# Adjacency rows in transfers of a whole, a half or a third of a tile, by the stage of the kernel

## What was changed

Rows of a tile go in one transfer for tiles 0 to 8 (32 KiB a partition), in two halves for tiles 9 to 23 and 43 to 47, and in thirds for tiles 24 to 42; the last tile's second half goes in five pieces (1024, 1024, 1024, 704, 320 columns). The first nine tiles use a ring of three slots: the row buffer (now 8208 columns) and chunk slots 20 to 27 and 28 to 35. Tiles 9 to 23 use the two halves of the row buffer and chunk slots 32 to 35. From tile 43 on the ring is two places of four chunk slots each and the two halves of the row buffer. Chunks of the early steps are kept out of the slots so used. The DRAM tensor of the rows has each transfer contiguous and no padding, and the sums of a tile lie behind the constant 1e-8, so that two of three fills go.

```diff
@@ module level
-THIRDS = (2736, 2736, 2720)
-THIRD_FIRST = (0, 2736, 5472)
-END_WIDTHS = (512, 512, 336)
-PIECE = THIRDS[0] // 2
-ROW_SLOTS = 6
+ROW_FLOATS = 8208
+THIRDS, HALF_ROWS = (2736, 2736, 2720), (4096, 4096)
+ROW_THIRDS = ((0, 2736), (2736, 2736), (5472, 2736))
+ROW_HALVES = ((0, 4096), (4096, 4096))
+WHOLE_UNTIL, EARLY_UNTIL, LATE_WIDE_FROM = 9, 24, 43
+EARLY_AT = {("early", 0, 0): range(32, 36), ("early", 1, 0): range(20, 28), ("early", 2, 0): range(28, 36)}
+EARLY_WHOLES = (("early", 1, 0), ("early", 2, 0))
+WIDE_SLOTS = 2
+WIDE = 4
+END_WIDTHS = (512, 512, 512, 352, 160)
...
-    _widths = [_w // 2 for _w in THIRDS for _ in range(2)]
+    _spans = (N,) if _n < WHOLE_UNTIL else THIRDS if EARLY_UNTIL <= _n < LATE_WIDE_FROM else HALF_ROWS
+    _widths = [_w // 2 for _w in _spans for _ in range(2)]
     if _n == OTHERS - 1:
-        _widths[4:] = [_w for _w in END_WIDTHS for _ in range(2)]
+        _widths[2:] = [_w for _w in END_WIDTHS for _ in range(2)]
...
+EARLY, MIDDLE, WIDE_ROWS = "early", "row", "wide"
+ROW_SLOT = (ring(0, WHOLE_UNTIL, [(MIDDLE, 0, N), *EARLY_WHOLES])
+            + ring(WHOLE_UNTIL, EARLY_UNTIL, [(MIDDLE, *half) for half in ROW_HALVES] + [(EARLY, 0, 0)])
+            + ring(EARLY_UNTIL, LATE_WIDE_FROM, [(MIDDLE, *third) for third in ROW_THIRDS]))
+ROW_SLOT += ring(LATE_WIDE_FROM, OTHERS - 1, [(WIDE_ROWS, i, 0) for i in range(WIDE_SLOTS)] + [(MIDDLE, *half) for half in ROW_HALVES])
...
@@ in_slots
+        banned = {s for rows, slots in EARLY_AT.items() for s in slots if i < len(CHUNKS) and CHUNKS[i][0] < (
+            EARLY_UNTIL if rows == (EARLY, 0, 0) else WHOLE_UNTIL) + 0.5}
         if i == len(CHUNKS):
             for _ in range(WIDE_SLOTS):
-                first = min(range(AT_SLOTS - 2), key=lambda s: max(last[held[b]] for b in range(s, s + 3)))
+                first = min(range(AT_SLOTS - WIDE + 1), key=lambda s: max(last[held[b]] for b in range(s, s + WIDE)))
...
@@ load_rows (SyncE)
-                source = rows[n, third, :, first - THIRD_FIRST[third]:first - THIRD_FIRST[third] + 2 * width]
-                sp.dma_start(row_slot(q)[:, 0:2 * width], source).then_inc(row_loaded[s], 16)
+                source = rows[ROWS_AT[q // 2]:ROWS_AT[q // 2] + T * width].rearrange("(p c) -> p c", p=T)
+                sp.dma_start(row_slot(q)[:, 0:width], source).then_inc(row_loaded[s], 16)
...
@@ wait_for_slot
+            early = [p for p, s in enumerate(ROW_SLOT) if s in EARLY_AT and at_slot[0] in EARLY_AT[s]]
+            if before is None and early:
+                last = early[-1]
+                for _, _, _, by, count in LOADS[2 * last:2 * last + 2]:
+                    engine.wait_ge(summed[by], count)
...
@@ GpSimd
-            nc.gpsimd.memset(sums[:, :, 0:MOST_SUMS], 0.0).then_inc(sums_filled, 1)
-            nc.gpsimd.memset(sums[:, :, MOST_SUMS:MOST_SUMS + 1], DEG_EPS).then_inc(sums_filled, 1)
+            nc.gpsimd.memset(sums[:, :, 0:1], DEG_EPS).then_inc(sums_filled, 1)
```

More of the change, by code:

```diff
@@ L31 @@
 OWN_PAIRS = OWN_TILES // 2
-THIRDS = (2736, 2736, 2720)
-THIRD_FIRST = (0, 2736, 5472)
-END_WIDTHS = (512, 512, 336)
-PIECE = THIRDS[0] // 2
-ROW_SLOTS = 6
+ROW_FLOATS = 8208
+AT_FLOATS = 1024
+THIRDS, HALF_ROWS = (2736, 2736, 2720), (4096, 4096)
[7 more added lines that the diff above has]
+END_WIDTHS = (512, 512, 512, 352, 160)
 LOADS, LOADS_OF, LOAD_STEP = [], [], []
@@ L56, with ring, shares_floats @@
 END_FROM = len(LOADS) - 2 * len(END_WIDTHS)
[L59 to L71, removed]
+ROWS_AT = [T * (N * LOADS[2 * p][0] + LOADS[2 * p][1]) for p in range(len(LOADS) // 2)]
+def ring(first_tile, before_tile, slots):
+    return [slots[i % len(slots)] for i in range((min(LOADS_OF[before_tile][0], END_FROM) - LOADS_OF[first_tile][0]) // 2)]
+EARLY, MIDDLE, WIDE_ROWS = "early", "row", "wide"
[3 more added lines that the diff above has]
+ROW_SLOT += ring(LATE_WIDE_FROM, OTHERS - 1, [(WIDE_ROWS, i, 0) for i in range(WIDE_SLOTS)] + [(MIDDLE, *half) for half in ROW_HALVES])
+ROW_SLOT += [(WIDE_ROWS, 0, 0), (WIDE_ROWS, 1, 0), (MIDDLE, 0, 4096), (MIDDLE, 4096, 4096)][len(ROW_SLOT[LOADS_OF[LATE_WIDE_FROM][0] // 2:]) % 4:][:1]
+ROW_SLOTS = sorted(set(ROW_SLOT))
+def shares_floats(a, b):
+    if a[0] != b[0]:
+        return False
+    if a[0] == MIDDLE:
+        return a[1] < b[1] + b[2] and b[1] < a[1] + a[2]
+    return a == b or a[0] == EARLY and not set(EARLY_AT[a]).isdisjoint(EARLY_AT[b])
+ROW_BEFORE = [max((b for b in range(p) if shares_floats(ROW_SLOT[b], ROW_SLOT[p])), default=None) for p in range(END_FROM // 2)]
+ROW_USE = [sum(ROW_SLOT[b] == ROW_SLOT[p] for b in range(p + 1)) for p in range(END_FROM // 2)]
+assert len(ROW_SLOT) == END_FROM // 2
 SUM_SLOTS = 4
-MOST_SUMS = len(LOADS_OF[-1])
+MOST_SUMS = max(len(loads) for loads in LOADS_OF)
 SUMS_BEGIN = {LOADS_OF[n][e]: n - SUM_SLOTS + 1 for n in range(SUM_SLOTS, OTHERS) for e in range(2)}
@@ L211, in in_slots @@
     for i, _ in enumerate(last):
+        banned = {s for rows, slots in EARLY_AT.items() for s in slots if i < len(CHUNKS) and CHUNKS[i][0] < (
+            EARLY_UNTIL if rows == (EARLY, 0, 0) else WHOLE_UNTIL) + 0.5}
         if i == len(CHUNKS):
             for _ in range(WIDE_SLOTS):
-                first = min(range(AT_SLOTS - 2), key=lambda s: max(last[held[b]] for b in range(s, s + 3)))
-                wide.append([(s, None, held[s]) for s in range(first, first + 3)])
-                held.update({s: len(last) - 1 for s in range(first, first + 3)})
+                first = min(range(AT_SLOTS - WIDE + 1), key=lambda s: max(last[held[b]] for b in range(s, s + WIDE)))
+                wide.append([(s, None, held[s]) for s in range(first, first + WIDE)])
+                held.update({s: len(last) - 1 for s in range(first, first + WIDE)})
         if i in JOINED:
@@ L219, in in_slots @@
         elif i + 1 in JOINED:
-            take(min(range(AT_SLOTS - 1), key=lambda s: (max(free_at(s), free_at(s + 1)), s % 2)), i)
+            take(min((s for s in range(AT_SLOTS - 1) if not {s, s + 1} & banned),
+                     key=lambda s: (max(free_at(s), free_at(s + 1)), s % 2)), i)
         elif SUM_SLOT not in held and i >= first_in_sum_slot and last[i] < NEVER:
@@ L223, in in_slots @@
         else:
-            take(min((s for s in range(AT_SLOTS + 1) if s < AT_SLOTS or (s in held and last[i] < NEVER)), key=free_at), i)
+            take(min((s for s in range(AT_SLOTS + 1) if s not in banned and (s < AT_SLOTS or (s in held and last[i] < NEVER))),
+                     key=free_at), i)
     return out, wide
@@ L296, in build_program @@
     nc = bass.Bass("TRN2", target_bir_lowering=False)
-    rows = nc.dram_tensor("rows", [OTHERS, len(THIRDS), T, 2 * PIECE], F32, kind="ExternalInput").ap()
+    rows = nc.dram_tensor("rows", [OTHERS * T * N], F32, kind="ExternalInput").ap()
     turned = nc.dram_tensor("turned", [len(CHUNKS), T, 2 * BANK], F32, kind="ExternalInput").ap()
@@ L311, in sem @@
             return ctx.enter_context(nc.semaphore(name))
-        row_sb = sb("row_sb", [T, ROW_SLOTS, PIECE])
+        row_sb = sb("row_sb", [T, ROW_FLOATS])
         at = sb("at", [T, AT_SLOTS, 2 * BANK])
@@ L360, in build_program @@
                for h in range(HALVES)]
-        row_loaded = [sem(f"row_loaded{s}") for s in range(ROW_SLOTS // 2 + WIDE_SLOTS)]
+        row_loaded = {s: sem(f"row_loaded_{s[0]}{s[1]}_{s[2]}") for s in ROW_SLOTS}
         end_loaded = [sem(f"end_loaded{i}") for i in range(len(END_WIDTHS))]
@@ L408, in build_program @@
         at_sum_filled = sem("at_sum_filled")
-        SUMS_FILLS = 3
+        SUMS_FILLS = 2
         FILLS = 1
@@ L421, in row_slot @@
         def row_slot(q):
[L422 to L426, removed]
+            kind, at_float, width = ROW_SLOT[q // 2]
+            if kind == MIDDLE:
+                return row_sb[:, at_float:at_float + width]
+            first = EARLY_AT[ROW_SLOT[q // 2]][0] if kind == EARLY else WIDE_SLOT[at_float][0][0]
+            slots = len(EARLY_AT[ROW_SLOT[q // 2]]) if kind == EARLY else WIDE
+            return at[:, first:first + slots, :].rearrange("p s c -> p (s c)")
         def row_sum(q):
@@ L430, in row_sum @@
             at_column = q - LOADS_OF[n][0]
-            return sums[:, n % SUM_SLOTS, at_column:at_column + 1]
+            return sums[:, n % SUM_SLOTS, at_column + 1:at_column + 2]
         def wait_for_chunk(engine, c):
@@ L463, in load_rows @@
             def load_rows(q):
-                n, first, width, _, _ = LOADS[q]
+                width = 2 * LOADS[q][2]
+                source = rows[ROWS_AT[q // 2]:ROWS_AT[q // 2] + T * width].rearrange("(p c) -> p c", p=T)
                 if q >= END_FROM:
@@ L468, in load_rows @@
                     wait_for_slot(sp, END_SLOT[i])
-                    source = rows[n, len(THIRDS) - 1, :, first - THIRD_FIRST[-1]:first - THIRD_FIRST[-1] + 2 * width]
-                    sp.dma_start(slot(END_SLOT[i])[:, 0:2 * width], source).then_inc(end_loaded[i], 16)
```

(22 more changed lines are left out.)

## What the kernel has to compute

```python
def gnn(x, adj, W, b):
    deg = adj.sum(axis=1)
    dis = (deg + 1e-8) ** (-0.5)
    a_norm = dis[:, None] * adj * dis[None, :]
    return (a_norm @ x) @ W.T + b

h = jnp.maximum(_layernorm(x, axis=-1), 0.0)     # x is [8192, 256], adj is [8192, 8192], float32
x = x + gnn(h, adj, L0_gnn_W, L0_gnn_b)
```

## Baseline

| what | value |
|---|---|
| time, median of 3 | 689.82 us (688.93 to 690.56) |
| profiled execution, its own time | 689.44 us |
| its span, slowest core (core 5) | 688.0 us |
| working cores 1, 3, 5, 7 | 686.4 to 688.0 us, mean granted TensorE clock 0.883 to 0.890 |
| TensorE busy | 514.5 us (75%) |
| GpSimd busy | 392.3 us (57%) |
| VectorE busy | 342.8 us (50%) |
| ScalarE busy | 242.0 us (35%) |
| DMA moved | 282.09 MB in 41,222 packets, mean 410 GB/s |

### Its profile

One profiled execution on the slowest core, in us unless ns is written; L12 is line 12 of the kernel. 1 busy time (PEld: TensorE's weight loads), 2 busy tenths in 40 slices (PEclk: granted clock), 3 DMA queues, 4 the chain that ended last, 5 costly groups with the idle time before them and its releaser, 6 DMA issues.

```text
span 688.0 us, 6376 instructions; the slowest of 8 cores (666.4 to 688.0 us)
## 1 busy us (share of the span) xinstructions
PE 514.5 (75%) x1272; PEld 257.8 (37%) x1272; DVE 342.8 (50%) x488; ACT 242.0 (35%) x370; POOL 392.3 (57%) x385
## 2 busy tenths in 40 slices
PE   0567657654525597967767685799789999999997
PEld 0323213222212233422222232344335546566886
DVE  3745545432543364454444644655446554654655
ACT  2434334222212243333232323441233333444551
POOL 2643633778999955456665676628888574100005
PEclk9888898887866699988977898999989999999999
DMA  8999999999999999999999999999999999999996
GB/s 323 412 398 425 426 423 424 422 422 418 421 420 417 425 411 423 426 421 418 424 425 420 422 414 411 401 403 423 420 418 425 417 417 385 383 423 422 423 417 234
DMA packets 41222, 282.09 MB, mean 410 GB/s; under 512 B 4576, under 2 KB 4704, under 8 KB 18912
## 3 DMA queue, kind: packets, MB, share of 16 engines
q1 hardware_dynamic: 37584, 275.14, 96.4%
q10 hardware_dynamic: 3600, 6.56, 2.5%
HBM read 279.58 MB, written 2.10 MB: 409 GB/s over the span
## 4 chain that ended last, share of the span: by engine, by line
DMA 65%; PE 15%; DVE 8%; POOL 7%; issue 3%; ACT 1%; POOLq 1%; SPq 1%; ACTq 0%; DVEq 0%
DMA row_sb<-rows 49%; PE acc L538 15%; DVE sums L676 7%; DMA at<-rows 6%; POOL at_sum L795 6%; DMA at<-turned 5%; DMA at<-x_own 3%; DMA xs<-x_others 1%; POOLq L851 0%; ACT row_sb L608 0%; POOL at L801 0%; DVE xs L701 0%; POOL dis_own L822 0%; ACT hd_own L638 0%; ACTq L456 0%
## 5 line engine op out<-in xcount | busy, mean ns | idle before, releaser
L538 PE MATMUL acc<-at,xs 128*128 128x512 f32 (+1 forms) x752 | 358.0, 636 | 151.5 <-ACT xs L614 151.4
L795 POOL TENSOR_TENSOR at_sum<-at_sum,at 128x512 f32<-128x512 f32 (+1 forms) x282 | 324.9, 1152 | 141.0 <-DMA at<-turned 109.8
L676 DVE TENSOR_REDUCE sums<-row_sb 128x1 f32<-128x1368 f32 (+1 forms) x135 | 212.5, 1574 | 280.3 <-DMA row_sb<-rows 279.9
L538 PEld LDWEIGHTS acc<-at,xs 128*128 128x128 f32 x752 | 158.5, 215 | 346.6 <-issue 343.9
L608 ACT ACTIVATE row_sb<-row_sb 128x1368 f32<-128x1368 f32 (+1 forms) x135 | 180.7, 1338 | 284.4 <-DMA row_sb<-rows 284.0
L538 PE MATMUL acc<-at,hd_own 128*128 128x512 f32 (+1 forms) x280 | 106.3, 531 | 0.4 <-ACT hd_own L638 0.4
L805 POOL TENSOR_TENSOR dis<-dis,mhalf 128x1 f32<-128x1 f32 x48 | 26.4, 550 | 105.6 <-DVE dis L681 105.6
L538 PEld LDWEIGHTS acc<-at,hd_own 128*128 128x128 f32 x280 | 53.1, 190 | 52.4 <-issue 50.5
L614 ACT ACTIVATE xs<-xs,dis 128x256 f32<-128x256 f32 x44 | 22.3, 508 | 108.6 <-POOL dis L805 108.6
L701 DVE TENSOR_SCALAR xs<-xs,mv,rstd 128x256 f32<-128x256 f32 x48 | 33.0, 695 | 2.2 <-POOL rstd L811 2.1
L811 POOL TENSOR_TENSOR rstd<-vare,mhalf 128x2 f32<-128x2 f32 x24 | 17.0, 707 | 23.0 <-DVE vare L696 23.0
(11 more groups left out here) (42 smaller groups left out, 127.7 us busy)
## 6 DMA issues: line engine op xcount, KB each, us to landing
row_sb<-rows SPq DMA_DIRECT2D x90, 1368.0 KB, 11.8
row_sb<-rows SPq DMA_DIRECT2D x45, 1360.0 KB, 12.7
at<-turned SPq DMA_DIRECT2D x64, 512.0 KB, 14.3
at<-turned SPq DMA_DIRECT2D x31, 1024.0 KB, 12.8
at<-rows SPq DMA_DIRECT2D x6, 1368.0 KB, 14.7
xs<-x_others ACTq DMA_DIRECT2D x24, 256.0 KB, 8.0
at<-rows SPq DMA_DIRECT2D x2, 1360.0 KB, 14.7
hd_own<-x_own SPq DMA_DIRECT2D x4, 512.0 KB, 12.6
```

The source lines that it names most:

```text
L538: last = pe.matmul(acc[h][a][:, at_column:at_column + T * CHUNKS[c][5]], scaled[:, h * T:(h + 1) * T], chunk_tile(c, j), start=(k == FIRST ...
L676: nc.vector.tensor_reduce(row_sum(q), row_piece(q), AX_X, ALU.add).then_inc(dve_summed, 1)
L795: nc.gpsimd.tensor_tensor(columns, columns, chunk_tile(c, j), ALU.add).then_inc(chunk_added, 1)
```

## Timing with the edit

About level: a run takes 0.36% less time than it did.

The changed kernel takes 687.80 us (median of 11 runs, 686.54 to 688.26) against 690.19 us for the kernel before (median of 11, 688.76 to 692.32): ratio 0.9964, 95% interval 0.9955 to 0.9972, so 2.4 us faster.

What follows compares the result with a forecast made beforehand. Bound by full DMA engines and TensorE's gapless backlog from 501.7 us, two chains ending within half a microsecond; packets -1.9, start -2, tail -0.2, tile 42 +1 sum to -3.1 us: 686.8 us, range 683.5 to 691.0.

Steps and rivals of the forecast that it cites:

- What bounds the kernel: Whole kernel: DMA engines full, TensorE gapless from 501.7 us; a microsecond won in the stream before then moves both chains.
- Packets, 1.9 us at 6 ns each: Row loads, nearly all before tile 24: 110 transfers for 146, 5,184 packets fewer at about 6 ns, 1.9 us won.
- The start, 2 us for more bytes in flight: Slices one and three: slow with only three thirds in flight; whole tiles in three slots should win 2 us.
- The tail's 0.2 us: End of the kernel: the last reduce covers 160 columns for 336, 0.2 us won.
- Tile 42 left in the narrow ring, +1 us: Rows at 560 to 600 us: tile 42 stays in the three-slot ring, costing the stream some 1 us.
- Early degrees up to 3 us later: Early tiles: degrees up to 3 us later after their last byte, reduce of 4096 columns for 1368; TensorE has room.
- The path to slower: SyncE's in-order queue: chunk loads blocked by barred slots and long reduces starve it by 5 us or so: 694 us; slower 0.16.
- The sum, 3.1 us: Whole kernel: -1.9 - 2 - 0.2 + 1 = -3.1 us, about 686.8 us; faster by over 0.2% 0.60.

## Afterwards

### Why the prediction was right, and where its terms were not

The main cause of the 2.4 us is that tiles 0 to 8 travel whole, 32 KiB a partition in one packet for three of 10.9 KB. With those tiles whole and the rings and cuts of all others as before, the kernel took 687.56 us (ratio 0.9974, 0.9960 to 0.9989); with those tiles alone back in thirds it took 689.61 us (ratio 1.0001), as long as the kernel before. That packet size is at work, and not more bytes in flight, shows in two further runs: thirds with the same 96 KiB a partition in flight took 689.25 us (ratio 1.0001), and the same transfers written in packets of 8 KiB took 693.03 us (ratio 1.0047).

**What bounds the kernel: right, with a leak at the end.** The prediction had the DMA stream full up to some 500 us and TensorE without a gap from there to its last matmul (the trace of the kernel before has one short wait of 0.42 us at 511 us on core 5), so that only what the stream wins before that wait counts fully. On core 5 the wait ended 2.64 us earlier and the last matmul 2.19 us earlier. With the rows in packets of 8 KiB the same wait ended 3.93 us later and the time rose by 5.7 us, of which some 1 us is unexplained. On core 1, the slowest of the profiled execution, the wait ended 1.25 us earlier and the last group of matmuls started 0.12 us later than before: a new wait of 1.13 us for a scaled x tile stands at 634 us, so the backlog can run out after all.

**Packets, 1.9 us at 6 ns each: the price was too low, and the place wrong in part.** The 6 ns were solved from two stretches whose rates differ by less than 1% (420 and 423 GB/s); 0.05 MB more or less in one of them moves the price by 2 ns, an estimate from the same two rows. Cutting the whole and half tiles into 8 KiB packets, with the same transfers, cost 10 ns a packet by the bytes moved up to 310 us; whole tiles back to thirds, with the same bytes in flight, 11.7 ns. The 15 tiles sent in halves, more than 40% of the packets saved, gave almost nothing: with them back in thirds the kernel took 687.30 us (ratio 0.9970) and moved 0.18 MB less by 310 us, 4 ns a packet. So the term's size came from the nine early tiles. The Trainium skill, page DMA: Bandwidth & Descriptors, section Measured (HBM→SBUF, 128 partitions, SWDGE, issued from GpSimd), puts the time of a 4 KB transfer down to 64 packets of about 10.5 ns. The 10 and 11.7 ns here are near it, though they are what a packet costs beside its bytes, in a queue of SyncE; the 4 ns of the middle are not.

**The start, 2 us for more bytes in flight: this is the step that failed.** The rates of slices one and three were low, and the prediction put them down to three thirds in flight. Slice one did not rise (323 GB/s to 321), the second and third did (412 and 398 to 441 and 425). But with nine slots of thirds, the same 96 KiB a partition in flight, the time was 689.25 us and with three slots 689.61 us, both at ratio 1.0001. Depth won 0.5 us of stream and no time. What the front gained and the saving of packets are one thing, counted in two terms.

**The tail's 0.2 us** is too small for these runs to show apart.

**Tile 42 left in the narrow ring, +1 us: not isolated.** The stream did lose late: from 560 to 650 us it moved 0.21 MB less than before on core 5 and 0.85 MB less on core 1, 0.5 and 2.0 us. With the early whole tiles and the old late ring the loss was 0.01 and 0.37 MB, so part of it belongs to the new late scheme, yet the time was the same within its interval (0.9974 for 0.9964). The remedy that the term implies made things worse: widening the new ring from tile 42 instead of 43 cost 3.1 us more, because places of four chunk slots were asked for before TensorE had freed them (one wait of 9.2 us). Waiting a tile with this wide ring avoids a cost.

**Early degrees up to 3 us later, where TensorE has room: no harm, but the delay was larger.** The prediction counted only the longer reduce. The first tile's last byte comes later too, so the scaling of the first x tile began at 41.49 us for 29.00 us (core 5; first the kernel before, then the changed kernel), 12.5 us later. It cost nothing that shows at the wait near 499 us.

```profile
29.00 0.51 ACT L614 ACTIVATE xs<-xs,dis 128x256 f32<-128x256 f32 x1 [4.44 <-POOL dis L805]
```

```profile
41.49 0.51 ACT L641 ACTIVATE xs<-xs,dis 128x256 f32<-128x256 f32 x1 [11.86 <-POOL dis L832]
```

**The path to slower,** blocked loads at the head of SyncE's order, did not come true. The blocked loads were there: chunk loads waited 16.7 us in two waits for the long sums of the early tiles, and SyncE's waits for TensorE's products rose from 36.4 to 51.2 us on core 5. But enough lay in flight, and the DMA share stayed at 9 tenths in every slice but the first and last. These are SyncE's waits in the changed kernel (total us, times, longest):

```profile
SPq L469 <- PE acc L565: 51.2, 15, 10.5
SPq L467 <- ACT at L635: 16.7, 2, 11.2
```

A starved queue of this kind, by another wait, came with the wide ring asked for from tile 42.

The sum, 3.1 us (its terms give 686.7 us from 689.82, where 686.8 was written), was close to 2.4 by luck, because the errors offset each other: a depth term of 2 us that the time does not show, against early packets priced at 6 ns instead of 10 to 12, and a cost of 1 us that the time does not show either. An estimate with the measured prices, 18 x 144 x 11.7 ns / 16 = 1.9 us for the early tiles and 15 x 144 x 4 ns / 16 = 0.5 us for the halves, gives 2.4 us.

The packets' own durations bear out that one price does not fit every length. Medians on core 5 are 313 ns for 8 KiB, 408 and 411 ns for the thirds (10,880 and 10,944 bytes), 613 ns for 16 KiB and 1218 ns for 32 KiB. The same row of a partition takes 1252 ns in quarters, 1230 in thirds, 1226 in halves and 1218 whole. So from thirds to halves one packet saved is worth 4 ns, and from halves to quarters each packet more costs 13 ns; by the bytes moved it was 4 and 10 ns (cutting the halves took 63.39 MB down to 62.73 from 160 to 310 us with 2,469 packets more). From thirds to whole the medians give 6 ns a packet, half of the 11.7 by the bytes; in the stretch from 60 to 115 us, where the means are 411 and 417 ns for the thirds (nine slots) and 1219 ns for 32 KiB, they give 12.

Open: why the lengths cost what they do; how much of it is the order in which DRAM is read, which changed with each cut, or the number of transfers, which fell with the early thirds; and how much of the lead of the halves is swallowed where the stream waits for TensorE at 390 to 450 us. None of these was isolated.

### What to carry to other kernels

Where the DMA engines are full, count packets and not only bytes, and do not carry one price a packet from one cut to another. Keep the transfers and the bytes in flight and change only the run length, and the price of a packet can be read from the bytes moved by a fixed time. Before a low rate at the start is put down to too little in flight, test depth and run length apart. A wider buffer borrowed from another engine's slots must be asked for only when that engine has freed them; in this in-order queue one request too early cost 3.1 us, more than all the larger packets had won (2.4 us).

### What the runs showed of the hardware that was not expected

Run length still matters far above a few KB. On core 5 the stretch from 60 to 115 us moved 23.12 MB in 8 KiB runs of the early tiles' rows, and 23.54 MB in 32 KiB runs (DMA view, first the kernel with 8 KiB packets, then the changed kernel):

```profile
DMA packets 3173, 23.12 MB, mean 420 GB/s; under 512 B 160, under 2 KB 160, under 8 KB 416
```

```profile
DMA packets 1527, 23.54 MB, mean 428 GB/s; under 512 B 160, under 2 KB 160, under 8 KB 441
```

That is 1.8% between 8 and 32 KiB a partition, with the DMA engines full in both.
